# Attention stage of a transformer kernel: projections in halves, maxima sent from ScalarE, three banks for query-major and two for key-major scores

### What does this kernel compute?

```python
x = L0_attn_x
xn = _layernorm(x, axis=-1)
x = x + _L0_attn_ref(xn, ...) + _L0_ffn_ref(xn, ...)
xn = _layernorm(x, axis=-1)
x = x + _L1_attn_ref(xn, ...) + _L1_ffn_ref(xn, ...)

def _L0_attn_ref(x, Wqkv, bqkv, Wout, bout):
    qkv = jnp.einsum('bsd,hde->bhse', x, Wqkv) + bqkv[None, :, None, :]
    q, k, v = jnp.split(qkv, 3, axis=-1)
    score = jnp.einsum('bhsd,bhtd->bhst', q, k)
    causal = jnp.tril(jnp.ones((s, s), dtype=bool))
    score = jnp.where(causal[None, None], score, -jnp.inf)
    attn = jax.nn.softmax(score / jnp.sqrt(jnp.asarray(HEAD_DIM, x.dtype)), axis=-1)
    y = jnp.einsum('bhst,bhtd->bhsd', attn, v)
    y = jnp.transpose(y, (0, 2, 1, 3)).reshape(b, s, d)
    return y @ Wout + bout
```

### What does the change do?

- Each projection (q, k, v, output) is issued in two halves, in two different steps; the tables place at most one piece of other work in most steps. The work of ScalarE and VectorE behind a projection follows its second half.
- The two DMAs that write a group's maxima into the stack are issued by ScalarE at step 4 of each 12, no longer by SyncE. The turn of the maxima moves from step 1 to step 2.
- Query-major scores have three banks and key-major ones two, where it was two and three. The waits before each unit follow.
- SyncE stores q and k in the order in which they become ready. The layernorm of the batch after next moves to later steps.

```diff
-TURN_BEFORE = 1
+TURN_BEFORE = 2
+A_BANKS, S_BANKS = 3, 2
...
-AT_X_T, AT_Q, AT_K, AT_OUT_T, AT_PROJ, AT_V, AT_LOGITS = (1, 3), (7, 27), (9, 30), (14, 17), (21, 25), (33, 37), 39
-AT_STATS, AT_RSTD, AT_NORM, AT_XB = (21, 22), 24, (28, 29, 30, 31), 33
-AT_SCORES, AT_CHOICE, AT_WEIGHTS, AT_RANK_SUMS, AT_RANKS = (4, 6), (7, 8), 10, 12, (15, 16, 18, 19, 20, 24)
+AT_X_T, AT_OUT_T, AT_LOGITS = (0, 2), (14, 16), 38
+Q_STEPS, K_STEPS, PROJ_STEPS, V_STEPS = ((4, 7), (24, 26)), ((9, 10), (27, 28)), ((19, 21), (22, 23)), ((31, 33), (34, 35))
+AT_Q, AT_K, AT_PROJ, AT_V = (tuple(steps[-1] for steps in t) for t in (Q_STEPS, K_STEPS, PROJ_STEPS, V_STEPS))
+AT_STATS, AT_RSTD, AT_NORM, AT_XB = (38, 39), 41, (42, 43, 44, 45), 46
+AT_SCORES, AT_CHOICE, AT_WEIGHTS, AT_RANK_SUMS, AT_RANKS = (4, 6), (7, 8), 10, 11, (15, 16, 18, 19, 20, 24)
 AT_SHARED = (3, 5, 8, 10)
-AT_VALUES, AT_COPY, AT_TURN, AT_DIVIDE = {5: (0, 3), 8: (1, 2)}, 11, 1, 2
+AT_SEND = 4
+AT_VALUES, AT_COPY, AT_TURN, AT_DIVIDE = {5: (0,), 6: (1,), 8: (3, 2)}, 11, 1, 2
...
+def part_at(table, at):
+
+    return [(m, steps.index(at)) for m, steps in enumerate(table) if at in steps]
...
-        s_bank, a_bank, out_bank, turn = bank[0:3], bank[3:5], bank[5], bank[6:8]
+        s_bank, a_bank, out_bank, turn = bank[0:S_BANKS], bank[S_BANKS:S_BANKS + A_BANKS], bank[5], bank[6:8]
...
-            return (units_before(g + 1, TURN_BEFORE) - 1) % 2
+            return (units_before(g + 1, TURN_BEFORE) - 1) % A_BANKS
...
-            def store_slots(of, half, places):
-
-                for a, slots in enumerate(places):
-                    for r in slots:
-                        to = dram["qk"][a, half * NH // 2:(half + 1) * NH // 2, r]
-                        sp.dma_start(to, of[:, 2 * a + half, :]).then_inc(qk_stored.sem, 16)
-
-            def store_hi(b, half):
+            def store_slots(of, a, half, slots):
+                for r in slots:
+                    to = dram["qk"][a, half * NH // 2:(half + 1) * NH // 2, r]
+                    sp.dma_start(to, of[:, 2 * a + half, :]).then_inc(qk_stored.sem, 16)
+
+            def store_stacks(b, half):
+                sp.wait_ge(qk_hi_s.sem, qk_hi_s.at(b, 2 * half + 1))
+                store_slots(qk_hi, 0, half, HI_SLOTS[0])
+                sp.wait_ge(q_lo_s.sem, q_lo_s.at(b, half + 1))
+                store_slots(qk_lo, 0, half, LO_SLOTS[0])
                 sp.wait_ge(qk_hi_s.sem, qk_hi_s.at(b, 2 * half + 2))
-                store_slots(qk_hi, half, HI_SLOTS)
-
-            def store_lo(b, half):
-                sp.wait_ge(q_lo_s.sem, q_lo_s.at(b, half + 1))
+                store_slots(qk_hi, 1, half, HI_SLOTS[1])
                 sp.wait_ge(k_lo_s.sem, k_lo_s.at(b, half + 1))
-                store_slots(qk_lo, half, LO_SLOTS)
-
-            def load_max(g):
-
-                b, pair0 = g // NG, GH // 2 * (g % NG)
-                sp.wait_ge(max_rows_s.sem, max_rows_s.at(g))
-                for par in range(2):
-                    row, of = HALF * par + STK, slice(GH // 2 * TT * par, GH // 2 * TT * (par + 1))
-                    to = q_stack[row:row + 1, b % 2, pair0:pair0 + GH // 2, :].rearrange("o h (t c) -> o (h t) c", t=TT)
-                    sp.dma_start(to, max_rows[of, g % 2, :]).then_inc(max_loaded[g % 2].sem, 16)
+                store_slots(qk_lo, 1, half, LO_SLOTS[1])

...
             for half in range(2):
-                store_hi(0, half)
-                store_lo(0, half)
+                store_stacks(0, half)
                 load_stacks(0, half)
                 if half == 0:
                     store_xT(0)
             store_xn(1)
-            load_max(0)
             for b in range(NB):
                 if b + 2 < NB:
                     load_x(b + 2)
-                load_max(NG * b + 1)
                 if b + 1 < NB:
                     store_xT(b + 1)
-                    store_hi(b + 1, 0)
-                    store_lo(b + 1, 0)
+                    store_stacks(b + 1, 0)
+                if b + 1 < NB:
                     load_stacks(b + 1, 0)
-                load_max(NG * b + 2)
-                load_max(NG * b + 3)
                 if b + 1 == NB:
                     sp.wait_ge(xT_stored.sem, xT_stored.at(0))
                     load_shared()
                 if b >= 1:
                     store_x1(b - 1)
                 if b + 1 < NB:
-                    store_hi(b + 1, 1)
-                    store_lo(b + 1, 1)
+                    store_stacks(b + 1, 1)
+                    load_stacks(b + 1, 1)
                 if b + 2 < NB:
                     store_xn(b + 2)
-                if b + 1 < NB:
-                    load_stacks(b + 1, 1)
-                    load_max(NG * b + 4)
...
-                act.activation(p32[:, s // GH % 2, s % GH, cols], s_bank[n][:, 0:cols.stop - cols.start],
+                act.activation(p32[:, s // GH % 2, s % GH, cols], s_bank[(U * s + n) % S_BANKS][:, 0:cols.stop - cols.start],
                                ACT.Exp).then_inc(p_exp.sem, 1)
...
+            def send_max(g):
+
+                b, pair0 = g // NG, GH // 2 * (g % NG)
+                act.wait_ge(max_rows_s.sem, max_rows_s.at(g))
+                for par in range(2):
+                    row, of = HALF * par + STK, slice(GH // 2 * TT * par, GH // 2 * TT * (par + 1))
+                    to = q_stack[row:row + 1, b % 2, pair0:pair0 + GH // 2, :].rearrange("o h (t c) -> o (h t) c", t=TT)
+                    act.dma_start(to, max_rows[of, g % 2, :]).then_inc(max_loaded[g % 2].sem, 16)
...
+            send_max(0)
...
+                    if at % (U * GH) == AT_SEND and group(s) <= GROUPS:
+                        send_max(group(s) - 1)
...
-            def q_products(b, m, to):
+            def q_products(b, m, c, to):
                 if m == 0:
-                    pe.wait_ge(xT_lo_s.sem, xT_lo_s.at(b))
-                elif b >= 2:
+                    pe.wait_ge(xT_lo_s.sem, xT_lo_s.at(b, c + 1))
+                elif c == 0 and b >= 2:
                     pe.wait_ge(x1_ready.sem, x1_ready.at(b - 2, 1))
-                elif b == 1:
+                elif c == 0 and b == 1:
                     pe.wait_ge(k_lo_s.sem, k_lo_s.at(b, 1))
                 cols = slice(m * P, (m + 1) * P)
-                three_products(pe, to[:, :], lambda c: wqkv_hi[:, c, cols], lambda c: wqkv_lo[:, c, cols],
-                               lambda c: xT_hi[:, c, :], lambda c: xT_lo[:, c, :], range(DC)).then_inc(qk_psum.sem, 1)
-
-            def k_products(b, m, to):
-                if m == 1 and b >= 2:
+                mm = three_products(pe, to[:, :], lambda c: wqkv_hi[:, c, cols], lambda c: wqkv_lo[:, c, cols],
+                                    lambda c: xT_hi[:, c, :], lambda c: xT_lo[:, c, :], (c,), first=c == 0, last=c == DC - 1)
+                if c == DC - 1:
+                    mm.then_inc(qk_psum.sem, 1)
+
+            def k_products(b, m, c, to):
+                if c == 0 and m == 1 and b >= 2:
                     pe.wait_ge(x1_ready.sem, x1_ready.at(b - 2))
-                elif m == 1 and b == 1:
+                elif c == 0 and m == 1 and b == 1:
                     pe.wait_ge(rt.sem, rt.at(0, 11))
                 cols = slice((2 + m) * P, (3 + m) * P)
-                three_products(pe, to[:, :], lambda c: wqkv_hi[:, c, cols], lambda c: wqkv_lo[:, c, cols],
-                               lambda c: xT_hi[:, c, :], lambda c: xT_lo[:, c, :], range(DC)).then_inc(qk_psum.sem, 1)
-
-            def v_products(b, g, to):
-                if b >= 1 and g == 0:
+                mm = three_products(pe, to[:, :], lambda c: wqkv_hi[:, c, cols], lambda c: wqkv_lo[:, c, cols],
+                                    lambda c: xT_hi[:, c, :], lambda c: xT_lo[:, c, :], (c,), first=c == 0, last=c == DC - 1)
+                if c == DC - 1:
+                    mm.then_inc(qk_psum.sem, 1)
+
+            def v_products(b, g, half, to):
+                if half == 0 and b >= 1 and g == 0:
                     pe.wait_ge(q32_s.sem, q32_s.at(b))
-                elif b >= 1:
+                elif half == 0 and b >= 1:
                     pe.wait_ge(k_lo_s.sem, k_lo_s.at(b))
-                for t in (2 * g, 2 * g + 1):
-                    tok = slice(t * P, (t + 1) * P)
-                    mm = three_products(pe, to[:, (t % 2) * D:(t % 2 + 1) * D],
-                                        lambda c: xT_hi[:, c, tok], lambda c: xT_lo[:, c, tok],
-                                        lambda c: wqkv_hi[:, c, 2 * D:3 * D], lambda c: wqkv_lo[:, c, 2 * D:3 * D], range(DC))
-                mm.then_inc(v_psum.sem, 1)
+                t = 2 * g + half
+                tok = slice(t * P, (t + 1) * P)
+                mm = three_products(pe, to[:, half * D:(half + 1) * D],
+                                    lambda c: xT_hi[:, c, tok], lambda c: xT_lo[:, c, tok],
+                                    lambda c: wqkv_hi[:, c, 2 * D:3 * D], lambda c: wqkv_lo[:, c, 2 * D:3 * D], range(DC))
```

(71 more changed lines are left out.)

### What did one profiled run look like?

How to read it: one execution, slowest core, us unless ns; L and a number is a source line. 1 busy time by engine, 2 the same in 40 slices (tenths; PEclk the granted TensorE clock), 3 DMA queues, 4 the chain that set the end, 5 groups by cost and what they waited for, 6 DMA issues and landing times. The chain is left out here.

```text
span 1303.8 us, 27648 instructions
## 1 busy us (share of the span) xinstructions
PE 1153.1 (88%) x9352; PEld 762.7 (58%) x9353; DVE 903.2 (69%) x2247; ACT 673.8 (52%) x1463; POOL 521.7 (40%) x752
## 2 busy tenths in 40 slices
PE   4888888888778888889999999999799999999998
PEld 2434444444444443368889988888465565465555
DVE  4767767666667766379756667677578778878766
ACT  2245444444444544446646666666456546546654
POOL 6132323232323222266634443442264474465434
PEclk9568788878888896799999999999799999999999
DMA  5428342323333340266533234435223222413302
GB/s 146 111 57 232 75 100 67 97 65 94 72 90 86 74 84 2 66 182 211 177 123 123 80 122 116 161 119 154 77 92 114 89 74 98 129 32 98 112 17 82
DMA packets 105783, 133.60 MB, mean 102 GB/s; under 512 B 11616, under 2 KB 93472, under 8 KB 104672
## 3 DMA queue, kind: packets, MB, share of 16 engines
q1 hardware_dynamic: 98784, 113.60, 30.3%
q0 software_dynamic: 6912, 18.88, 5.0%
HBM read 84.70 MB, written 47.58 MB: 101 GB/s over the span
## 5 line engine op out<-in xcount | busy, mean ns | idle before, releaser
L592 ACT ACTIVATE p<-bank 128x384 f32<-128x384 f32 (+1 forms) x384 | 189.2, 531 | 283.8 <-PE bank L988 177.8
L795 DVE TENSOR_REDUCE neg_max<-bank 128x1 f16<-128x512 f32 (+3 forms) x384 | 225.2, 599 | 151.5 <-PE bank L969 148.8
L482 POOL TENSOR_SCALAR_AFFINE_SELECT p<-p 128x256 f32<-128x256 f32 x256 | 104.3, 414 | 352.0 <-ACT p L592 352.0
L964 PE MATMUL bank<-k_stack,q_stack 48*128 48x384 f16 (+3 forms) x512 | 147.1, 353 | 63.6 <-DVE neg_max L795 55.7
L988 PE MATMUL bank<-q_stack,k_stack 49*128 49x512 f16 (+1 forms) x256 | 97.6, 414 | 20.7 <-DMA q_stack<-max_rows 17.2
L1006 PE MATMUL bank<-p,v_aug 128*32 128x512 f32 (+3 forms) x1024 | 97.4, 506 | 0.8 <-DVE o_rows L774 0.8
L1431 POOL DMA_INDIRECT fetched<-xn_dram,token_now x80 | 80.3, 1004 | 42.9 <-POOL token_now L1427 30.7
L964 PEld LDWEIGHTS bank<-k_stack,q_stack 48*128 48x128 f16 x512 | 43.5, 101 | 89.6 <-DVE neg_max L795 74.0
L2071 POOL TENSOR_TENSOR he_lo<-he_sq,he_hi 128x512 f16<-128x512 f32 x64 | 79.9, 1270 | 37.0 <-ACT he_hi L2160 37.0
L2060 POOL TENSOR_TENSOR up_lo<-up_sq,up_hi 128x512 f16<-128x512 f32 x32 | 43.8, 1399 | 120.7 <-ACT up_hi L2117 120.7
L968 PE MATMUL bank<-mask_cols,mask_rows 64*128 64x64 bf16 (+1 forms) x384 | 86.6, 225 | 0.0
(11 more groups left out here) (347 smaller groups left out, 3541.1 us busy)
## 6 DMA issues: line engine op xcount, KB each, us to landing
w_bc<-wT_dram SPq DMA_DIRECT2D x8, 2048.0 KB, 8.3
y_routed_dram<-y SPq DMA_DIRECT2D x37, 256.0 KB
qk_dram<-qk_hi SPq DMA_DIRECT2D x64, 128.0 KB
w<-in_w SPq DMA_DIRECT2D x10, 704.0 KB, 6.8
q_stack<-qk_dram SPq DMA_DIRECT2D x30, 192.0 KB, 4.4
k_stack<-qk_dram SPq DMA_DIRECT2D x30, 192.0 KB, 4.9
pack<-in_pack SPq DMA_DIRECT2D x12, 342.0 KB, 4.1
xr<-in_x SPq DMA_DIRECT2D x8, 512.0 KB, 5.3
```

The costliest lines, as they stand in the source:

```text
L482: pool.affine_select(out=diagonal, in_=diagonal, pattern=[[0, 2], [1, P]], compare_op=ALU.is_ge, fill=0.0, base=0, channel_multiplier=-1). ...
L592: act.activation(p32[:, s // GH % 2, s % GH, cols], s_bank[n][:, 0:cols.stop - cols.start], ACT.Exp).then_inc(p_exp.sem, 1)
L795: dve.tensor_reduce(to, a_bank[c % 2][:, 0:len(pairs) * w].rearrange("p (x w) -> p x w", w=w), AX.X, ALU.max, negate=True).then_inc(a_max. ...
L964: pe.matmul(to[:, at * w:(at + 1) * w], q_stack[stack, u, pair0 + h, j * P:(j + 1) * P], k_stack[stack, u, pair0 + h, 0:w], start=at == 0, ...
```

### What were the times without the change?

| What | Value |
|---|---|
| Time, median of 3 runs | 1298.33 us (1295.35 to 1309.85) |
| Profiled execution: time, span | 1305.61 us, 1303.8 us |
| Granted TensorE clock, mean over the span | 0.914 |
| Busy over the span: TensorE, VectorE, ScalarE, GpSimd | 1153.1, 903.2, 673.8, 521.7 us |
| 180 to 240 us: TensorE, VectorE, ScalarE, GpSimd | 49.00, 42.09, 27.78, 17.88 us of 60 |
| Granted clock, 180 to 240 us | 0.87 |

### What was expected?

The prediction took the attention stage to be bound by TensorE and what it waits for, with no arithmetic going away. It summed 38 + 14 + 11 - 8 = 55 us off 1298.3, giving 1243 us, range 1208 to 1275.

### Faster or slower?

The edit saved 5.6% of the run time.

| | Before | After |
|---|---|---|
| Median | 1298.55 us (1295.35 to 1309.85, 4 runs) | 1227.73 us (1224.5 to 1231.83, 4 runs) |
| Ratio after / before | | 0.9442, 95% interval 0.9377 to 0.9506 |
| Profiled execution: time, span | 1305.61, 1303.8 us | 1231.83, 1230.1 us |
| Busy over the span: TensorE, VectorE, ScalarE | 1153.1, 903.2, 673.8 us | 1122.1, 898.4, 685.9 us |
| Mean granted clock | 0.914 | 0.956 |

The kernel is 71 us faster by the medians; the two profiled executions, from which all that follows is read, lie 73.7 us apart. First, where in the span. These are the busy times by stretch (columns as in the earlier trace rows, then the granted clock, the DMA share and GB/s): of the kernel before, the attention stage from 32 us to 545 us and all that follows.

What follows compares the result with a forecast made beforehand.

Steps and rivals of the forecast that it cites:

- Waits for VectorE: Attention stage: three query-major banks and half projections remove three fifths of TensorE's 63.3 us of waits for VectorE, 38 us.
- Waits for the DMA: Attention stage: maxima sent from ScalarE no longer queue behind SyncE's waiting stores; 14 of 17.2 us go.
- New waits, 8 us: Attention stage: two key-major banks instead of three bring new waits for ScalarE, its DMA issues included, 8 us.
- The clock, 11 us: Attention stage: fewer gaps keep TensorE's granted clock higher, 0.86 over 240 to 480 us before; gain 11 us.
- Half projections make the steps of TensorE more even: Attention stage: evener steps, together with three query-major banks, were to remove 38 us of waits for VectorE.
- The way to the other side: ScalarE's extra pieces delay exponentials 0.2 us in each of 384 units, 77 us; about 1320 us; slower by over 1%: 0.06.

### Why was the prediction right, and where a term was mis-sized?

The forecast was 1243 us, made of 38 us of waits for VectorE, 14 us of waits for the DMA of the maxima, 11 us by the clock, less 8 us of new waits for ScalarE. The kernel took 1227.73 us, within the range, 71 us less than before instead of 55. The mechanism was the right one, fewer waits of TensorE and with them a higher clock; the sizes of its terms were not, and part of the agreement is luck.

- **Main cause.** In the attention stage TensorE hardly waits for a row maximum any more (65.8 to 1.9 us in all), waits less for the DMA of the maxima (17.2 to 6.6 us), and runs at a higher granted clock (0.81 to 0.92). The stage went from 513.0 to 439.4 us: 44.4 us by less idle time (88.3 to 43.9 us) and 29.2 us by shorter busy time for the same matmuls.
- **No part of the change does it alone.** In the kernel before, the rings of banks alone gave 1.1%, the sending by ScalarE alone 0.6%, and the new tables (with halves) alone 2.1%. Rings and sending together gave 4.4%, rings and tables 4.2%, sending and tables 4.1%, all three 5.6%. The waits stand behind each other: with the rings alone the waits for a maximum fell from 55.7 to 3.0 us and those for the maxima's DMA rose from 17.2 to 52.3 us, as SyncE had stores to issue and to wait for, and four loads to issue, before that DMA. So the terms of 38 us for the banks and 14 us for the sending, written as if each stood for itself, came only because the parts came together: in the kernel before, the rings alone took 14 us off (1.1%) and the sending 8 us (0.6%).
- **Waits for VectorE, "three fifths of 63.3 us".** Undersized: before, the three kinds of wait for a maximum make 65.8 us in the stage; after, 1.7 + 0.2 us are left. That is nearly 64 us against 38. The reason given for the rest to stay, that VectorE comes nearer to its limit, did not hold: it is busy 341.85 of 439.40 us in the stage, against 345.59 of 513.00 before, and the waits went all the same. Rings and tables each take most of the largest wait away by themselves, from 55.7 us to 3.0 us (rings alone) and to 20.5 us (tables alone).
- **Waits for the DMA, "14 of 17.2 us".** Measured 17.2 to 6.6 us, 10.6 us. With the sending alone put back to SyncE they were 25.1 us and the ratio to the kernel before was 0.9577 instead of 0.9442.
- **New waits, 8 us.** Too small: 12.3 + 1.6 us for an exponential in the ring of two, where 2.6 us stood before, and some 18 us more that were not foreseen (6.3 us for the copy of the rank sums, 4.2 and 3.7 us for low parts of o and x, 4.3 us for the stacks). The mistakes in the waits cancel by luck: 38 + 14 - 8 = 44 us of idle time were forecast and 44.4 us came.
- **The clock, 11 us.** With the waits cancelling, this is the term that moved the total. It was set down without a working. The busy time of TensorE in the stage fell by 29.2 us, 29.2 - 11 = 18.2 us more, and the result lies 1243 - 1227.73 = 15.3 us below the forecast. That fewer gaps keep the clock higher is only half of what the runs show: the tables alone took 26.8 us of idle time away and left the clock at 0.83 and the busy time at 427.3 us (0.81 and 424.7 us before), so the sum of the idle time does not settle it. That the clock is behind the shorter busy time shows in single matmuls: those of the output projection with 256 columns took 346 to 350 ns in the mean before and 273 to 278 ns after. But the busy time does not follow the clock alone: with whole projections in the changed kernel it was 380.5 us in the profiled execution, at 0.91. Before, TensorE ran at a clock of 0.50 from 270 to 280 us though busy 4.35 and 4.03 us of each 5; after the change it kept 1.00 from 280 to 285 us, busy 3.83 of 5 us.
- **"Half projections make the steps of TensorE more even."** They pay only in the ring of two. In the changed kernel whole projections took 1230.5 us, the same as halves within the interval. With two query-major and three key-major banks and the maxima sent by ScalarE, whole projections cost 1.7% (ratios to the kernel before of 0.9754 and 0.9586), and not by waiting: the idle time of the stage was 53.4 against 52.3 us, the busy time 434.0 against 402.5 us, at a granted clock of 0.77 against 0.89.
- **The way to the other side**, ScalarE falling behind a ring of two by 0.2 us in each of 384 units: 35 units waited, 13.9 us in all, 0.7 us at most.
- **Left open.** What in the tables gives their 2.1% alone. The halves (with the products with the values moved) count in the ring of two, 1.7%; the later layernorm gave 0.8% there, but the intervals overlap (0.9511 to 0.9662 with it, 0.9615 to 0.9708 without). The moved steps of the projections and the order of the stores were not tried by themselves. Why the clock comes out as it does in each kernel is open too: its gain is measured, not derived.

The Trainium skill, TensorE: Matmul & The Clock Gate, in the section "A second HAM failure mode: psum-queue depth-cycling", tells of a kernel that goes around PSUM banks and stands briefly so often that its clock swings between the two levels, at a cost in throughput. The traces are in line with it: with two query-major banks, the maxima sent by ScalarE and whole projections, no wait of TensorE in the stage was longer than 1.2 us, and its granted clock there was 0.77. That these short waits are what lowers it is not shown.

The Trainium skill, DMA: Bandwidth & Descriptors, in the section "Issuing engines are not separate DMA queues", says that DMAs issued from different engines run on the same DMA engines, so that another issuing engine saves only the issuer's time. No run here shows the sharing by itself; what the runs show as the gain of the move is the place in the order of issue, 25.1 to 6.6 us of waits.

### What carries over to other kernels?

When a loop has several waits of like size behind one another, price a change against the second wait too: run or argue it with the next one still in place. Here taking only the first away cut waits of 55.7 us to 3.0 us and raised those behind them by 35.1 us. Small transfers that the critical engine needs should not be issued by an engine that first has to wait for stores to land and to issue bulk loads: with the rings of banks alone changed, one pair of them was ready at 249.41 us and issued at 255.50 us. Where TensorE's clock is granted below full in the stage, count what a steadier stream gives back in busy time; here it was 29 us beside 44 us of idle time.

### What did the runs show of the hardware?

**The same idle time went with quite different clocks.** Two kernels with two query-major and three key-major banks, the new tables and the maxima sent by ScalarE, one with halves and one with whole projections, had 52.3 and 53.4 us of idle time in the stage and clocks of 0.89 and 0.77 there. Stretches of 4 us (length, PE busy, clock, DMA share, GB/s), first with halves, then with whole projections:

```profile
208.00:212.00 4.00, 2.99 (x23) 0.52 0.46 66
212.00:216.00 4.00, 4.00 (x43) 0.63 0.00 0
216.00:220.00 4.00, 3.13 (x28) 1.00 0.34 122
```

```profile
220.00:224.00 4.00, 2.67 (x49) 0.90 0.98 139
224.00:228.00 4.00, 3.95 (x29) 0.50 0.01 1
228.00:232.00 4.00, 3.74 (x30) 0.50 0.00 0
232.00:236.00 4.00, 3.75 (x20) 0.50 0.38 133
236.00:240.00 4.00, 4.00 (x25) 0.50 0.46 131
240.00:244.00 4.00, 3.58 (x41) 0.96 0.14 41
```

Both fall from 2.4 to 1.2 GHz (with halves the stretch before the first had 1.00); TensorE is busy 2.99 and 2.67 of 4 us in the first stretch of each. With halves the clock is low for some 7 us (0.52 and 0.63 in two stretches); with whole projections it stays at 1.2 GHz for 16 us, though TensorE is busy 15.44 of 16 us there. Why it stays is not settled by these runs.

**Issuing these DMAs takes ScalarE's queue as long as SyncE's.** These are the issues of the maxima, before (SyncE) and after (ScalarE); the numbers are ns, least, median and most, then the first and the last start in us:

```profile
L382 SPq DMA_DIRECT2D q_stack<-max_rows x64: 626/645/1372, 42.4 to 527.8; - x64
```

```profile
L598 ACTq DMA_DIRECT2D q_stack<-max_rows x64: 627/627/1478, 39.5 to 453.6; - x64
```

64 issues of 0.63 us are 40 us of ScalarE's time, which its busy time does not count. It had them to spare: in the stage it is busy 246.16 of 439.40 us.
